# Last routed feed-forward: slots given per pass of 512 tokens, from tables of fixed size, instead of from one ranking of all 2048 tokens

## The chip, the cores and the metric

The kernel runs on one core of one Trainium2 chip. The metric is the device time of one launch in microseconds (us), the median of several runs. Beside it stands a profiled execution, from which the trace comes: for each of the engines PE (TensorE), DVE (VectorE), ACT (ScalarE), POOL (GpSimd) and SP (SyncE, which only issues DMAs here) it has every instruction with its start, its duration and what ended the idle time before it.

## The reference

A two-layer perceiver block on `x` of 64 x 32 tokens of width 256 (2048 rows). Each layer is cross attention, self attention and a routed feed-forward, each added to `x` after a layer norm. The change is about the last of the six steps:

```python
x = hidden_states.reshape(-1, h)                 # 2048 rows of 256, layer norm done
probs = jax.nn.softmax(x @ gate_w.T, axis=-1)    # 8 experts
topw, sel = jax.lax.top_k(probs, 2)
topw = topw / jnp.sum(topw, axis=-1, keepdims=True)
...
gate, up = gu[..., :F], gu[..., F:]              # F = 1024, gu = x @ gate_up_w[e]
hact = up * jax.nn.gelu(gate, approximate=False)
out = sum over the two chosen experts of topw * (hact @ down_w[e])
```

and, before it, `x = x + attn(layernorm(x))`, a self attention with 16 heads whose softmax runs over the heads.

## The kernel before

Rows are held as 16 tiles of 128 rows (`TILES`); a pass (`TPC` = 4 tiles, 512 rows) is the unit in which the attentions and the routers work, so there are 4 passes (`PASSES`). `X` is the residual in SBUF; each row has four spare words behind it (`XE1` = 260), for two weights, the first expert's number and the row's number, so that a row carries its routing data with it (1040 bytes).

The last two steps are `small_attentions` (tag L1, some 127 us, written out pass by pass, no loop) and `routed_ffn1`. The second has three blocks, and between blocks all engines meet at a barrier.

*Block 1* (layer norm and logits, four passes, L1719 to L1813). SP issues small tables (L1733 to L1735), stores all of `X` into `out` (L1736, since the results are later added to it), loads row numbers (L1739, L1740), writes zeros over the 39 slot tiles of `x_slots` in HBM (L1742; 5.19 MB) and over 128 spare rows of `out` (L1744), and issues the weights of experts 0 and 1. The other engines do for each pass: moments (DVE L144, L148), the inverse deviation (POOL L166, L168), the shift (DVE L154), the normalised rows (ACT L185), their transposes (PE L1759), copies out of PSUM (DVE L1782), logits (PE L1766), and POOL copies the normalised rows over `X` (L1809), once the store of `X` has landed.

*Block 2* (routing, L1838 to L1933), for all 16 tiles at once. DVE finds the two best experts of each row (L1859, L1862), one-hot vectors and their sum (L1867, L1872); PE counts, for each row, the rows before it in its tile with the same expert, and all of the tile (L1924, L1925); DVE sums over tiles (L1886), from the totals gets the number of slot tiles of each expert (L1888 to L1892) and where each expert begins (L1894), and only then the slot of each row (L1896 to L1906). The slots of an expert follow each other, each expert begins at a new tile of 128. POOL then issues 32 indirect DMAs (L1932), 16 tiles times 2 choices, each of which scatters 128 rows of 1040 bytes to their slots in HBM, and waits for all of them. SP meanwhile issues the weights of experts 2 to 6. One expert's weights are 3.15 MB: `in_ffn_gu`, 2 MB in runs of 8 KB, and `in_ffn_d`, 1 MB in runs of 1 KB. The routing's temporaries lie where expert 7's weights will be (`carve`).

*Block 3* (experts, L1950 to the end). 39 slot tiles (`SLOT_TILES`) are computed in order, whatever the routing: SP loads slot tile t+1 from HBM (L1981) while PE works on tile t: transposes (L1994), gate and up products (L2004), transposes of the hidden rows (L2014), down product (L2027). DVE scales the result (L2122) and POOL adds it to `out` by an indirect DMA (L2074). Tiles 0 and 1 are written out, the rest is a loop over pairs. Expert 7's weights are issued behind slot tiles 0 and 1. PE waits for all of experts 0 to 6 before tile 0.

What sets the order: each engine runs its own program in the order it is written, DMAs of SP go through one queue in the order they are issued, POOL's indirect DMAs through another, and both are served by the same 16 DMA engines.

## Time and profile before

| | us |
|---|---|
| median of 3 runs (1839.18 to 1842.52) | 1839.97 |
| the profiled execution's own time | 1849.83 |
| its span, first to last instruction | 1848.1 |
| self attention of layer 1, from its first instruction to its last | 1139.9 to 1265.7 |
| blocks 1 and 2 of the last feed-forward | 1266.7 to some 1360 |
| block 3, from PE's first instruction to the end of the span | 1366.0 to 1848.1 |
| PE busy over the span | 1555.2 (84%) |
| mean granted TensorE clock, as a share of full speed | 0.919 |

Times in the trace are us from the start of the span. A row of the timeline reads: start, duration, engine, line, operation, output <- inputs, shapes, count, and in brackets the idle time of the engine just before and what ended it. "SPq" is an instruction with which SP issues a DMA; it is long when SP can't hand the DMA over yet. Rows that are merged (x4, x8) have the duration of all of them together.

### The profile page before, as it was taken

Reading aid. Unit: us, or ns where it says so; the run is one execution under the profiler, and the core shown is the slowest. Engines: PE = TensorE matmul, PEld = TensorE weight load, DVE = VectorE, ACT = ScalarE, POOL = GpSimd, SP = SyncE. Lnnn points to the kernel's source line nnn. Section 1 sums busy time; section 2 is a strip of 40 time slices with the busy share of each in tenths; the row PEclk is TensorE's granted clock in tenths of the full one; section 3 lists DMA queues with packets and bytes.
Section 4 is the critical chain, followed back from the end, with each engine's and each line's share of the span. In section 5 each row is a group of like instructions: output and inputs, shape, how many; then the busy total and the mean of one; then the engine's idle time right before and its main releaser. Section 6 shows DMA issues by size and latency. Waiting matters only on the chain. (4 is left out here: it accounts for less than half of the span.)

```text
span 1848.1 us, 35986 instructions
## 1 busy us (share of the span) xinstructions
PE 1555.2 (84%) x12194; PEld 1144.2 (62%) x12195; DVE 937.8 (51%) x2527; ACT 749.3 (41%) x1657; POOL 608.5 (33%) x606
## 2 busy tenths in 40 slices
PE   6998752958999999999999997875149999999997
PEld 3665441746878888887878785554115555555554
DVE  3677733446767667575757573684302222222222
ACT  4655320335666666666666663551001111111111
POOL 3567413553524243333424241453421111111111
PEclk9999955878999999999999998995569999999999
DMA  4000065742312121221212121005961111111111
GB/s 125 26 3 2 2 171 193 236 144 69 86 36 81 43 71 51 63 57 57 64 49 71 43 72 30 2 3 171 399 244 23 23 20 23 23 23 20 23 23 12
DMA packets 118503, 132.74 MB, mean 72 GB/s; under 512 B 18565, under 2 KB 111749, under 8 KB 116357
## 3 DMA queue, kind: packets, MB, share of 16 engines
q1 hardware_dynamic: 108180, 113.63, 20.6%
q0 software_dynamic: 10224, 17.78, 4.3%
q8 instruction: 64, 1.05, 0.2%
q14 instruction: 35, 0.28, 0.1%
HBM read 99.87 MB, written 31.50 MB: 71 GB/s over the span
## 5 line engine op out<-in xcount | busy, mean ns | idle before, releaser
L1301 PE MATMUL L1x_pS<-L1x_ctx_t_parts,L1x_queries_to_context 128*128 128x258 f32 x1536 | 212.0, 288 | 13.2 <-DVE L1x_probs L1534 12.2
L1301 PEld LDWEIGHTS L1x_pS<-L1x_ctx_t_parts,L1x_queries_to_context 128*128 128x128 f32 x1536 | 197.2, 191 | 19.3 <-DVE L1x_probs L1534 8.6
L1301 PE MATMUL L1x_pM<-L1x_qt_parts,L1x_ctx_parts 128*128 128x512 f32 x768 | 196.6, 405 | 14.2 <-DVE L1x_qt_parts L1523 12.7
L1642 POOL TENSOR_TENSOR L1x_ctx_t_parts<-L1x_ctx_t,L1x_ctx_t_parts 128x514 fp32r<-128x514 f32 x64 | 76.8, 1199 | 388.5 <-ACT L1x_ctx_t_parts L1600 388.5
L2074 POOL DMA_INDIRECT out<-L1fe_y,L1fe_rows x39 | 60.8, 1559 | 424.4 <-DVE L1fe_y L2122 403.2
L2056 ACT ACTIVATE all_x<-L1fe_pG 128x512 f32<-128x512 f32 x78 | 46.6, 597 | 333.6 <-PE L1fe_pG L2004 333.6
L1301 PEld LDWEIGHTS L1x_pM<-L1x_qt_parts,L1x_ctx_parts 128*128 128x128 f32 x768 | 140.3, 188 | 54.6 <-DVE L1x_qt_parts L1523 17.6
L1613 ACT ACTIVATE L1x_pS<-L1x_pS,L1x_neg_max 128x257 f32<-128x257 f32 x256 | 114.8, 449 | 100.6 <-DVE L1x_neg_max L1516 94.0
L2027 PE MATMUL L1fe_pY<-L1f_w_experts,all_x 128*128 x624 | 146.5, 388 | 9.3 <-ACT all_x L2064 9.2
L2004 PE MATMUL L1fe_pG<-L1f_w_experts,all_x 128*128 x312 | 148.6, 599 | 1.2 <-DVE all_x L2084 1.2
L2004 PE MATMUL L1fe_pU<-L1f_w_experts,all_x 128*128 x312 | 147.7, 596 | 0.0
L2115 DVE COPY all_x<-L1fe_pH 128x512 f32<-128x512 f32 x39 | 26.9, 691 | 225.0 <-PE L1fe_pH L2014 225.0
L2027 PEld LDWEIGHTS L1fe_pY<-L1f_w_experts,all_x 128*128 128x128 f32 x624 | 116.5, 192 | 32.9 <-issue 18.3
L1523 DVE TENSOR_TENSOR L1x_qt_parts<-L1x_pA,L1x_qt_parts 128x512 fp32r<-128x512 f32 x128 | 87.1, 686 | 72.6 <-ACT L1x_qt_parts L1572 72.6
L1516 DVE TENSOR_REDUCE L1x_neg_max<-L1x_pS 128x1 f32<-128x257 f32 x256 | 106.0, 418 | 26.9 <-PE L1x_pS L1301 26.9
L1534 DVE TENSOR_SCALAR L1x_probs<-L1x_pS,L1x_recips 128x256 f32<-128x256 f32 x256 | 112.1, 480 | 5.2 <-DVE L1x_recips L1530 0.2
L2004 PEld LDWEIGHTS L1fe_pU<-L1f_w_experts,all_x 128*128 128x128 f32 x312 | 56.9, 191 | 78.8 <-issue 78.7
L1633 POOL TENSOR_TENSOR L1x_ctx_parts<-L1x_ctx,L1x_ctx_parts 128x512 fp32r<-128x512 f32 x64 | 81.8, 1278 | 51.6 <-ACT L1x_ctx_parts L1606 51.6
L2004 PEld LDWEIGHTS L1fe_pG<-L1f_w_experts,all_x 128*128 128x128 f32 x312 | 59.6, 192 | 60.3 <-issue 58.4
L716 POOL TENSOR_TENSOR L_s<-L_s,L_mx 128x512 f32<-128x512 f32 x48 | 53.2, 1126 | 115.9 <-DVE L_mx L578 115.3
L1474 DVE SCALAR_TENSOR_TENSOR L1x_queries_to_context<-L1x_pS,L1x_queries_to_context 128x256 fp32r<-128x256 f32 x160 | 56.9, 414 | 62.9 <-ACT L1x_queries_to_context L1558 61.9
L1649 POOL TENSOR_TENSOR L1x_ctx<-L1x_ctx,L1x_ctx_last_rows 128x512 f32<-128x512 f32 x64 | 82.5, 1290 | 0.0
(250 smaller groups left out, 2915.9 us busy)
## 6 DMA issues: line engine op xcount, KB each, us to landing
L1x_ctx_t<-in_ctxT SPq DMA_DIRECT2D x64, 257.0 KB, 2.7
L1x_ctx<-in_ctx SPq DMA_DIRECT2D x64, 256.0 KB, 2.8
L1f_w_experts<-in_ffn_gu SPq DMA_DIRECT2D x8, 2048.0 KB, 18.8
L1x_ctx_last_rows<-in_ctx_last SPq DMA_DIRECT2D x64, 128.0 KB, 3.0
L1f_w_experts<-in_ffn_d SPq DMA_DIRECT2D x8, 1024.0 KB, 16.2
x_slots<-L0fr_zeros SPq DMA_DIRECT2D x1, 6168.0 KB, 27.9
L0fe_xs<-x_slots SPq DMA_DIRECT2D x24, 257.0 KB, 3.3
L0f_w_experts<-in_ffn_w SPq DMA_DIRECT2D x4, 1540.0 KB, 17.5
```

Of the source, the lines that this page charges most:

```text
L1301: mm = nc.tensor.matmul(out, lhs(x), rhs(y), start=(first and n == 0), stop=(last and n == len(PARTS) - 1))
L1474: ins = nc.vector.scalar_tensor_tensor(out=Gr[:, 1, m, :, h * L:(h + 1) * L], in0=src, scalar=XD ** -0.5, in1=Gr[:, 0, m, :, h * L:(h + 1) ...
L1516: nc.vector.tensor_reduce(NM[:, i, t:t + 1], pS[t][:, 0:SK], AX.X, ALU.max, negate=True).then_inc(s_nm, 1)
L1523: nc.vector.tensor_tensor(PTr[:, 1, k, :], pA[k][:, :], PTr[:, 0, k, :].bitcast(F32), ALU.subtract).then_inc(s_plo, 1)
L1534: nc.vector.tensor_scalar(PRv[:, i, t, :], pS[t][:, 0:KT * P], RC[:, i, t:t + 1], None, ALU.mult).then_inc(s_p, 1)
L1613: nc.scalar.activation(pS[t][:, 0:SK], pS[t][:, 0:SK], ACT.Exp, bias=NM[:, i, t:t + 1], accum_out=SM[:, i, t:t + 1]).then_inc(s_e, 1)
L1633: nc.gpsimd.tensor_tensor(CXr[:, i, 1], CX[:, i, :, :], CXr[:, i, 0].bitcast(F32), ALU.subtract).then_inc(s_cxl, 1)
L1642: nc.gpsimd.tensor_tensor(CTr[:, i, 1, :, 0:SK], CT[:, :, :], CTr[:, i, 0, :, 0:SK].bitcast(F32), ALU.subtract).then_inc(s_ctl, 1)
L1649: nc.gpsimd.tensor_tensor(CX[:, i, :, :], CX[:, i, :, :], CL[:, i, :].unsqueeze(1).to_broadcast([P, KT, D]), ALU.subtract).then_inc(s_cxd, 1)
L2004: mm = nc.tensor.matmul(bank[n][:, :], XST[:, i, k, :], W[:, bass.ds(e * WE + (k * 2 * F1 + off + n * 512), 512)], start=(k == 0), stop=(k ...
L2027: mm = nc.tensor.matmul(pY[:, :], HT[:, f, :], W[:, bass.ds(e * WE + (GU + f * D), D)], start=(f == 0), stop=(f == FT1 - 1))
L2074: pool.indirect_dma_start(out, bass.IndirectOffsetOnAxis(ap=ID[:, t:t + 1], axis=0), Y[:, t % 2, :], None, bounds_check=P + TOK - 1, oob_i ...
```

## The change

1. A class `SlotTables` holds the small tables and is made before the self attention. Their loads, the zeroing and the store of `X` move into the SP program of the self attention: the tables and the zeros behind that attention's own weights, the store of each pass of `X` when the pass has been updated (`s_x`). POOL writes the source of the zeros (`ZR`, 128 x 1040) at the start of that block.
2. Slots are sparse: `x_slots` has 160 tiles (`VT_TILES`) and expert e begins at row 2048 e, so that a row's slot is `first_row` + the count so far + its rank, and needs no totals. The area to zero grows from 39 to 160 tiles, 21.3 MB.
3. Blocks 1 and 2 are one block. The layer norm runs for pass 0 and then for passes 1 to 3 together; ACT writes the normalised rows into `X` itself and copies the transposes out of PSUM. For each pass DVE runs `route`, `weights` and `slots`, PE `turn`, `logits` and `ranks`, and POOL issues the pass's 8 scatters when its slots are known. The tables that tell PE which expert a slot tile has, and now SP in which of the 160 tiles it lies (`T32`), follow the last pass.
4. SP issues experts 0 to 6 at the start of this block, with nothing ahead of them.
5. Block 3 reads the place of each slot tile from `T32` into a register, has 8 tiles written out, and PE waits for expert t before tile t (t < 8).

```diff
+                    if slots is not None:
+                        slots.begin(sp, ZR)
+                        for c, (dst, rows_of_x) in enumerate(slots.stores):
+                            sp.wait_ge(s_x, (c + 1) * TPC)
+                            sp.dma_start(dst, rows_of_x).then_inc(slots.x_stored[c], 16)
...
+    def begin(self, sp, zeros):
+        for dst, src in self.loads:
+            sp.dma_start(dst, src).then_inc(self.loaded, 16)
+        sp.wait_ge(self.made, 1)
+        sp.dma_start(self.xs.rearrange("(t p r) d -> p t (r d)", p=P, r=4),
+                     zeros[:, :].unsqueeze(1).to_broadcast([P, VT_TILES // 4, 4 * XE1])).then_inc(self.zeroed, 16)
+        sp.dma_start(self.out[0:P, :], zeros[:, 0:D]).then_inc(self.zeroed, 16)
...
+                    moments(0, TPC)
+                    shift(1, 0, TPC)
+                    moments(TPC, TILES)
...
+                    shift(2, TPC, TILES)
+                    for c in range(PASSES):
+                        route(c)
+                        weights(c)
+                        slots(c)
-                    step(nc.vector.scalar_tensor_tensor(
-                        out=BS[:, :, :], in0=TB[:, 0:NE1].unsqueeze(1).to_broadcast([P, TILES, NE1]), scalar=float(P),
-                        in1=CP[:, 0:TILES, :], op0=ALU.mult, op1=ALU.add))
-                    step(nc.vector.tensor_tensor(SL[:, :, :], pR[:, :, :], BS[:, :, :], ALU.add))
...
+                    turn(0)
+                    for c in range(PASSES):
+                        logits(c)
+                        if c + 1 < PASSES:
+                            turn(c + 1)
+                        ranks(c)
...
+                    for c in range(PASSES):
+                        norm(c)
+                        across(c)
+                        if c > 0:
+                            exps(c - 1)
...
-                    pool.wait_ge(s_pos, 1)
-                    for t in range(TILES):
-                        for i in range(TOP):
+                    pool.wait_ge(pre.zeroed, 32)
+                    for c in range(PASSES):
+                        pool.wait_ge(s_wt, c + 1)
+                        pool.wait_ge(s_pos, c + 1)
+                        for t in range(c * TPC, c * TPC + TPC):
+                            for i in range(TOP):
...
                         wait(sp, s_ws, t - 1)
-                        sp.dma_start(XS[:, i, :], xs.rearrange("(t p) d -> p t d", p=P)[:, bass.ds(t, 1), :]
+                        tile = sp.value_load(T32[0:1, bass.ds(t, 1)], min_val=0, max_val=VT_TILES - 1)
+                        sp.dma_start(XS[:, i, :], xs.rearrange("(t p) d -> p t d", p=P)[:, bass.ds(tile, 1), :]
...
+                        if isinstance(t, int) and t < NE1:
+                            pe.wait_ge(s_we[t], 32)
-                    pe.wait_ge(s_we, NWE - 32)
```

On SP, before, from the end of the self attention on (names: output <- input, then the shape; `L1f_w_experts` holds the experts, and in block 1 the temporaries too):

```order
L341 DMA L_odd<-in_odd 128x1
L335 UNCONDITIONAL_BRANCH
L1731 UNCONDITIONAL_BRANCH
L1733 DMA L1f_w_experts<-in_ffn_rT 128x2x8
L1734 DMA L1f_w_experts<-in_before 128x128
L1735 DMA L1f_w_experts<-in_iota 128x8
L1736 DMA out<-all_x 128x16x256
L1739 DMA all_x<-in_row_no 128x16x1
L1740 DMA L1f_partition_no<-in_partition_no 128x1
L1742 DMA x_slots<-L1f_w_experts 128x39x260
L1744 DMA out<-L1f_w_experts 128x256
L1707 DMA L1f_w_experts<-in_ffn_gu 128x2x2048
```

The same place on SP now (the attention's last weight is again `L_odd`; L1802 begins the merged block):

```order
L342 DMA L_odd<-in_odd 128x1
...
L1715 DMA all_x<-in_row_no 128x16x1
L1715 DMA L1s_partition_no<-in_partition_no 128x1
L1717 DMA x_slots<-L_zeros 128x40x1040
L1719 DMA out<-L_zeros 128x256
L358 DMA out<-all_x 128x4x256 x4
L336 UNCONDITIONAL_BRANCH
L1802 UNCONDITIONAL_BRANCH
L1750 DMA L1f_w_experts<-in_ffn_gu 128x2x2048
```

Everything that stood between the attention and the first expert's weights now stands inside the attention's block; between the branch of the new block and the weights nothing is left.

On DVE, before, the end of the routing (`L1f_slots` is what POOL waits for):

```order
L1886 TENSOR_TENSOR L1f_w_experts<-L1f_w_experts,L1fr_pC 128x8 x16
L1888 TENSOR_TENSOR L1f_w_experts<-L1f_w_experts 128x8x15
L1891 TENSOR_REDUCE L1f_w_experts<-L1f_w_experts 128x8
L1892 TENSOR_SCALAR L1f_w_experts<-L1f_w_experts 128x8
L1894 TENSOR_TENSOR L1f_w_experts<-L1f_w_experts 128x1 x8
L1896 SCALAR_TENSOR_TENSOR L1f_w_experts<-L1f_w_experts 128x128
L1899 TENSOR_TENSOR L1f_w_experts<-L1fr_pR,L1f_w_experts 128x128
L1901 TENSOR_TENSOR L1f_w_experts<-L1f_w_experts 128x128 x2
L1904 TENSOR_REDUCE L1f_w_experts<-L1f_w_experts 128x16 x2
L1906 CAST L1f_slots<-L1f_w_experts 128x32
```

and now the end of pass 0 and the beginning of pass 1 on the same engine:

```order
L1894 TENSOR_TENSOR all_x<-L1f_w_experts,all_x 128x4
L1901 TENSOR_TENSOR L1f_w_experts<-L1f_w_experts,L1fr_pC 128x8 x4
L1902 TENSOR_TENSOR L1f_w_experts<-L1fr_pC,L1f_w_experts 128x32
L1906 TENSOR_TENSOR L1f_w_experts<-L1f_w_experts 128x32 x2
L1909 TENSOR_REDUCE L1f_w_experts<-L1f_w_experts 128x4 x2
L1911 CAST L1f_slots<-L1f_w_experts 128x2x4
L1868 COPY L1f_w_experts<-L1fr_pL 128x32
L1871 MAX L1f_w_experts<-L1f_w_experts 128x8 x4
```

The slots of four tiles are known before the logits of the next four are looked at, and the steps on the totals have gone behind the last pass.

## Rows read from the trace of the kernel before

**Rows 1.** Stretches: length, busy us by engine, PEclk, DMA share, GB/s

```profile
1268.00:1302.00 34.00, 22.90 (x96) 18.58 (x96) 12.35 (x50) 8.31 (x16) 11.03 (x24) 0.50 1.03 328
1302.00:1317.00 15.00, 1.22 (x4) 0.93 (x4) 12.59 (x112) 0.22 (x1) 0.44 (x1) 0.50 1.05 390
1317.00:1357.00 40.00, 0.00 (x0) 0.00 (x0) 0.26 (x2) 0.00 (x0) 30.39 (x32) 0.50 1.03 404
```

**Rows 2.** Timeline, from the last routing step to PE's first work on experts

```profile
1316.09 0.18 DVE L1906 CAST L1f_slots<-L1f_w_experts 128x32 uint32<-128x32 f32 x1
...
1316.56 1.06 POOL L1932 DMA_INDIRECT x_slots<-all_x,L1f_slots  x1 [19.99 <-DVE L1f_slots L1906]
...
1355.88 0.96 POOL L1932 DMA_INDIRECT x_slots<-all_x,L1f_slots  x1 [0.30 <-issue]
1363.69 0.82 SPq L1981 DMA_DIRECT2D all_x<-x_slots  x2
...
1365.98 0.66 PE L1994 MATMUL L1fe_pX<-all_ident,all_x 128*128 128x128 f32 x2 [57.22 <-DMA all_x<-x_slots]
```

**Rows 3.** DMA, 1268 to 1366: GB/s in 40 slices; by queue packets, MB, share

```profile
GB/s 217 340 328 177 350 337 337 334 332 284 391 418 354 405 421 367 366 418 393 365 412 419 374 396 422 420 393 384 420 423 409 378 415 421 416 380 365 25 0 139
...
q1 hardware_dynamic: 19343, 29.88, 85.9%
q0 software_dynamic: 1536, 4.26, 11.2%
```

**Rows 4.** Timeline, the first pass of the last router, and SP's store beside it

```profile
1268.10 0.43 SPq L1736 DMA_DIRECT2D out<-all_x  x1
...
1269.13 1.02 POOL L168 TENSOR_TENSOR L1f_w_experts<-L1f_w_experts,all_mhalf 128x4 f32<-128x4 f32 x1
...
1270.38 2.08 ACT L185 ACTIVATE L1f_w_experts<-all_x,L1f_w_experts 128x256 f32<-128x256 f32 x4 [12.09 <-DVE L1f_w_experts L154]
...
1271.12 2.07 PE L1759 MATMUL L1fl_pT<-all_ident,L1f_w_experts 128*128 128x128 f32 x8 [6.20 <-ACT L1f_w_experts L185]
...
1274.44 1.39 DVE L144 BATCH_NORM_STATS2 L1f_w_experts<-all_x 128x6 f32 x4
...
1274.57 3.58 PE L1766 MATMUL L1fl_pL<-L1f_w_experts 128*128 128x8 f32 x16 [1.38 <-DVE L1f_w_experts L1782]
```

**Rows 5.** POOL's groups by form: busy us, mean ns, idle

```profile
L168 POOL TENSOR_TENSOR L1x_ln_rstd<-L1x_ln_var_eps,all_mhalf 128x2 f32<-128x2 f32 x8 | 5.7, 713 | 0.6
```

**Rows 6.** Timeline, the router of layer 0, which works pass by pass

```profile
255.65 1.04 ACT L986 COPY L0fr_xt<-L0fr_pT 128x512 f32<-128x512 f32 x2
...
260.41 0.29 DVE L903 TENSOR_TENSOR L0fr_logits<-L0fr_pL,L0fr_router_b 128x128 f32<-128x128 f32 x1 [5.04 <-PE L0fr_pL L869]
...
262.23 0.68 DVE L913 TENSOR_SCALAR L0fr_onehot<-L0fr_iota,L0fr_idx 128x32 f32<-128x32 f32 x4
...
272.23 0.84 DVE L921 TENSOR_TENSOR L0fr_counted<-L0fr_counted,L0fr_pC 128x32 f32<-128x32 f32 x4
```

**Rows 7.** Timeline, an indirect DMA of layer 0 beside a long DVE operation

```profile
397.13 2.29 DVE L1133 TENSOR_TENSOR L1w_wk_parts<-L1w_mixed_context,L1w_wk_parts 128x2048 fp32r<-128x2048 f32 x1 [7.04 <-ACT L1w_wk_parts L1157]
397.32 2.94 POOL L1166 DMA_INDIRECT y_rows<-L0fe_y,L0fe_rows  x1 [0.30 <-issue]
```

**Rows 8.** DMA issues: KB each, median us from issue to landing

```profile
x_slots<-L0fr_zeros SPq DMA_DIRECT2D x1, 6168.0 KB, 27.9
...
x_slots<-L1f_w_experts SPq DMA_DIRECT2D x1, 5070.0 KB, 18.8
```

**Rows 9.** Timeline, the layer-1 self attention: POOL's start, last weight, a gap of PE

```profile
1141.80 0.20 POOL L166 TENSOR_TENSOR L_ln_var_eps<-L_ln_mean_var,all_eps 128x4 f32<-128x4 f32 x1 [29.03 <-DVE L_ln_mean_var L148]
...
1144.82 0.43 SPq L341 DMA_DIRECT2D L_odd<-in_odd  x1
...
1255.58 1.04 PE L431 MATMUL L_psR<-L_probs_t,L_v 32*32 32x64 f32 x57 [1.20 <-issue]
```

**Rows 10.** Timeline, the last addition to the output

```profile
1840.50 1.56 POOL L2074 DMA_INDIRECT out<-L1fe_y,L1fe_rows  x1 [6.75 <-DVE L1fe_y L2122]
```

More of the change, by code:

```diff
@@ L282, in small_attentions @@
         OT = sb("o_t", [P, KT, CH])
+        ZR = sb("zeros", [P, 4 * XE1]) if slots is not None else None
         ln = layer_norm_buffers(a)
@@ L763, in steps @@
                         add_bias(n)
+                if slots is not None:
+                    nc.gpsimd.memset(ZR[:, :], 0.0).then_inc(slots.made, 1)
                 layer_norm_pool(nc, pool, 0, s, ln)
@@ L1688, in routed_ffn1 @@
         X = XP[:, :, 0:D]
-        DW, W1, E0, RN = (XP[:, :, D + n] for n in range(4))
+        DW, W1, E0 = (XP[:, :, D + n] for n in range(3))
         GU, WE = KT * 2 * F1, KT * 2 * F1 + FT1 * D
@@ L1871, in _, with moments @@
-                    step(ins)
-                    nc.vector.tensor_tensor(CN[:, :, :], OH[:, 0], OH[:, 1], ALU.add).then_inc(s_cn, 1)
-                    nc.vector.memset(CP[:, 0, :], 0.0)
-                    step(nc.vector.memset(TB[:, 0:1], 0.0))
+                        ins.then_inc(s_step, 1)
+                        dve.wait_ge(s_step, count[0])
+                    def moments(first, last):
+                        for t in range(first, last):
+                            nc.vector.bn_stats(ST[:, t, :], X[:, t, :]).then_inc(s_st, 1)
+                        dve.wait_ge(s_st, last)
+                        take_wait(nc, g)
+                        for t in range(first, last):
+                            nc.vector.bn_aggr(MV[:, t, :], ST[:, t, :]).then_inc(s_mv, 1)
@@ new lines, in slots @@
+                    def slots(c):
+                        dve.wait_ge(s_rk, c + 1)
+                        for t in range(TPC):
+                            n = c * TPC + t
+                            step(nc.vector.tensor_tensor(CP[:, n + 1, :], CP[:, n, :], pC[c % 2][:, 1, t, :], ALU.add))
+                        nc.vector.tensor_tensor(SL[:, own(c), :], pC[c % 2][:, 0], CP[:, own(c), :], ALU.add
+                                                ).then_inc(s_rd, 1)
+                        dve.wait_ge(s_rd, c + 1)
+                        for i in range(TOP):
+                            ins = nc.vector.tensor_tensor(SX[:, i, own(c)], SL[:, own(c), :], OH[:, i, own(c)], ALU.mult)
+                        step(ins)
+                        for i in range(TOP):
+                            ins = nc.vector.tensor_reduce(PF[:, i, own(c)], SX[:, i, own(c)], AX.X, ALU.add)
+                        step(ins)
+                        nc.vector.tensor_copy(POS[:, :, own(c)], PF[:, :, own(c)]).then_inc(s_pos, 1)
@@ L1919, in _, with norm @@
-                    nc.scalar.activation(EX[:, :], DF[:, :], ACT.Exp).then_inc(s_ex, 1)
-                @block.tensor
-                def _(pe):
-                    pe.wait_ge(s_cn, 1)
-                    nc.tensor.matmul(pR[:, :, :], TRI[:, :], CN[:, :, :], start=True, stop=True)
-                    nc.tensor.matmul(pC[:, :, :], ONE[:, :], CN[:, :, :], start=True, stop=True).then_inc(s_rk, 1)
+                    def norm(c):
+                        act.wait_ge(s_nb, 1 if c == 0 else 2)
+                        act.wait_ge(pre.x_stored[c], 16)
+                        for t in range(c * TPC, c * TPC + TPC):
+                            nc.scalar.activation(X[:, t, :], X[:, t, :], ACT.Identity, bias=NB[:, t:t + 1],
+                                                 scale=RS[:, t:t + 1]).then_inc(s_xn, 1)
@@ new lines, in across, with exps @@
+                    def across(c):
+                        act.wait_ge(s_xt, c + 1)
+                        wait(act, s_lg, c - 1)
+                        for k in range(KT):
+                            nc.scalar.copy(XT[c % 2][:, k, :], pT[c % 2][k][:, :]).then_inc(s_xte, 1)
+                    def exps(c):
+                        act.wait_ge(s_df, c + 1)
+                        nc.scalar.activation(EX[:, own(c)], DF[:, own(c)], ACT.Exp).then_inc(s_ex, 1)
+                    for c in range(PASSES):
[3 more added lines that the diff above has]
+                            exps(c - 1)
@@ L1963, in tiles @@
             def tiles(eng, step, drain, between=lambda: None):
-                step(0, 0)
-                step(1, 1)
-                between()
-                with eng.Fori(1, NT_ // 2) as j:
+                for t in range(NE1):
+                    step(t, t % 2)
+                    if t == 1:
+                        between()
+                with eng.Fori(NE1 // 2, NT_ // 2) as j:
                     step(j * 2, 0)
```

305 lines of the change are left out of this document (151 added, 154 removed).

## The prediction

> **What bounds the kernel now.** I read the stretches first. From 1268 to 1357 the DMA engines are full (share 1.03 to 1.05) and PE is nearly idle, above all in the last 55 us, at half clock [rows 1]. Then the timeline at the end of this: the slots are known at 1316.3, POOL issues 32 scatters, one each 1.268 us ((1355.88 - 1316.56)/31), ends at 1356.84, the first slot tile's load is issued at 1363.69 and PE begins at 1365.98, after 57.22 us without work [rows 2]. From there to the end PE is the bound, tile after tile, and no tile's work is changed. So the stretch from 1266 to 1366 is what the change can shorten, and two chains share it nearly to the end: POOL's (routing, then 40 us of scatters) and the DMA engines' (34 MB, from about 1268.9 to 1358.6 [rows 3]: of the slices of 2.45 us the one that ends at 1358.6 still has 365 GB/s, the next 25). Either alone would have kept PE waiting; the change has to shorten both.
>
> **POOL's chain, step by step.** In the trace the first pass of the router is normalised by ACT from 1270.38 to 1272.46, transposed until 1273.19 [rows 4]. Now ACT copies two banks, 1.04 [rows 6], to 1274.3, and PE needs 3.58 for the logits [rows 4]: 1277.9. Meanwhile DVE does the moments of 12 tiles, three times 1.39 [rows 4] and some 1.1 for the aggregates, to about 1275.7. POOL's power takes 0.71 for 2 columns and 1.02 for 4 [rows 4, 5], so 0.155 a column and 2.3 for 12; with the addition before it, 1278.2, and the shift 1278.4. So the big norm, not the logits, lets DVE begin `route(0)`. The same steps on 4 tiles took layer 0's router 2.5 (260.41 to 262.23 + 0.68) [rows 6]: 1280.8. The weights of pass 0 wait for an exponential that stands on ACT behind pass 1: norm 2.1, transposes 0.7 behind it, copies 1.04, exponential 0.25, so 1282.6. Then four small steps and some ten more for the slots, at 0.21 each (0.84 for four [rows 6]) about 0.85 and 2.0: 1285.4, and 0.3 until POOL starts, as at 1316.27 to 1316.56 [rows 2]. Two corrections: SP has one store to issue between the last update of `X` and the barrier, 0.43 [rows 4]. First scatter: **1286.2**, 30.4 earlier than before. Each further pass takes DVE, PE and ACT some 6 us against the 10.1 us of POOL's 8 scatters, so POOL runs through: 31 x 1.268 + 0.96, to 1326.5. The tables for block 3 follow the last pass on DVE, done near 1310, hidden behind the scatters.
>
> **What DVE does to the scatters.** They now run beside DVE work. The one place where that is seen is [rows 7]: a scatter that begins 0.19 after a DVE operation with two SBUF inputs takes 2.94 instead of 0.96, which is the rest of that operation, 2.10, and less than 0.1 more 0.96. In the new block such operations after the first scatter are some 21 in passes 1 to 3 and 13 in the tail, all of 0.16 to 0.45, together about 6.5 us. If each of them held POOL for its full length the scatters would end 6.5 later; if POOL is held only when a scatter's start falls into one (6.5 of 40 us, so 5 scatters of 32, each by half an operation) 0.5. A gain is excluded. I take 0.5: 1326.9. The Trainium skill (GPSIMD Engine Reference, Key points) says that GpSimd shares its SBUF interfaces with VectorE and contends with instructions that have two SBUF inputs; the trace agrees (2.94 against 0.96), and by that rule at its hardest this would be the rival below with 6.5.
>
> **From the last scatter to PE.** Before, 6.85 from the end of the last scatter's issue to the tile load's (1356.84 to 1363.69) [rows 2], with the queue of experts just running out. Now experts are still queued, so the last scatters land later; 0 to 3 us, I take 1.4 (about one scatter more). The load of the slot's place into a register on SP is not in this trace; nearest are register operations of well under 0.1, and I put 0.1 to it, 1 at most. Tile load issued: 1335.3. It took 2.15 to land, then 0.14 [rows 2]: PE at 1337.6.
>
> **The DMA engines' chain.** Seven experts are 22.0 MB, the scatters 4.26 [rows 3], the last pass's store 0.52: 26.8 MB. Gone from here are the zeros (5.2), the other stores (1.6) and the tables. Rate: 404 GB/s with scatters and experts together, 390 with experts alone [rows 1]. They begin some 0.9 earlier than before, at 1268.0, as only one store is ahead of them: 1268.0 + 26.8/0.400 = 1335.0; at 390 1336.7, at 360, a tenth less, 1342.4. The tile load goes through the same queue as the experts, behind the last of them; by 1335.3 that queue is as good as empty. So both chains meet again, at **1337.5**, and I take that: **28.5** less than 1365.98.
>
> **The parts that moved into the attention.** The zeros grow from 5.2 to 21.3 MB. They are issued behind the attention's last weight (1144.82 [rows 9]) and seven tables, near 1150. The two fills of the trace made 226 and 276 GB/s (6.3 MB in 27.9, 5.2 in 18.8 [rows 8]), so 94 or 77 us: done by 1227 to 1244, where the attention ends at 1265.7 and POOL asks at 1286. The stores of passes 0 to 2 follow in 1.5 us each. POOL's memset of 1040 words falls where POOL waits for the first moments, until 1141.80 [rows 9], 1.9 us after the block begins; at 1 to 2 ns a word, an estimate, it takes 1 to 2, so at most a few tenths come out. So this is costed at nothing, and its cover is the attention's empty DMA queue. The engines beside it: ACT's normalising takes 2.08 for 4 in the full DMA stretch [rows 4], the same as elsewhere. The Trainium skill (Trainium Architecture — The Big Picture, What this means for kernel authors) has it that engine lanes and DMA ports of SBUF can't contend; the trace agrees with that 2.08, and the sum is the same by both. What may suffer is the fetching of instructions, of which the attention has long straight code (rivals).
>
> **Block 3.** Tiles have the same work. Six more tiles are written out; before, pairs in and out of the loop followed at the same pace, so nothing. PE's first 7 us stay at half clock, since it is idle before as before.
>
> **The end.** `SlotTables` frees its semaphores at the very end, one more clearing with a barrier: POOL has 4 there instead of 3. The last addition is issued until 1842.06 [rows 10], and its landing and three such clearings fill the 6.0 us to the end, 1848.1; so one costs at most 2. I take 1.0, bounds 0 and 2.
>
> **Sum.** -28.5 + 1.0 = -27.5. The profiled execution (1849.83) would be 1822.3; it stood 9.9 above the median, and the change takes the same us from both: 1839.97 - 27.5 = **1812.5**.
>
> **Rivals.**
> *Code comes late during the fill.* PE has gaps in the attention that nothing but issue explains, such as 1.20 us at 1255.58 [rows 9], with the DMA engines empty. If the fill, 80 us with full DMA engines, stretches or adds eight such gaps, 5 to 10 us are lost: 1817 to 1822. For it: a fill with 4 KB runs, and straight code. Against: layer 0's router ran its straight code beside a full DMA queue and each of its waits has an engine as its end [rows 6]. 0.12.
> *DVE holds POOL* by the rule above: 6.5 - 0.5 later, PE at 1343.5, 1818.5. 0.08.
> *The DMA engines are slower than now* with nothing but experts and scatters, at 360: 1342.4 and one more for the tile load behind them, 6 later than I have it, 1818.5. 0.07.
> *The fill is slow.* It decides from the point where it is unfinished at 1286, that is below 21.3/136 = 156 GB/s, and makes the kernel slower than before if it takes over 136 + 27.5 us, below 130 GB/s; at 120 it would end at 1327, PE would begin at 1378, and the time be 1853. The lowest slice with zeros in it is 177 [rows 3], the means are 226 and 276, so 0.03.
> *The passes don't overlap:* something in the chain of pass 0 waits for all passes, and the scatters begin some 15 later; then only the removed steps count and the time is 1827. The order of the instructions speaks against it. 0.03.
>
> **How the numbers follow.** Forecast 0.67, own range 1809 (POOL's chain 2 us shorter, nothing at the end) to 1816 (DMA at 390, the tile load behind it, 1.4 in the landing doubled). With the three rivals of 0.12, 0.08 and 0.07, most of which lie below 1820, a range of 1808.5 to 1820 holds 8 in 10. Faster by over 0.2% (3.7 us, about what a measurement of this kernel can tell from no change): 0.96. Slower 0.03, within 0.2% 0.01.
>
> **What would show it.** In the profile of the changed kernel: first scatter at 1286 +- 2 and a spacing of 1.27 to 1.3; DMA share full from 1268 to about 1335 and PE's first transpose at 1337 +- 2, with a DMA as its releaser; the fill done by 1245; attention from 1139.9 to 1265.7 as before; block 3 as long as before, 482 + 1. Wrong would be: gaps of PE in the attention, scatters of over 1.1 us, or a tile load that waits much longer than 2.15 to land.

## The result, and the profile after

The changed kernel took 1827.74 us, the median of 6 runs (1822.33 to 1830.17). The kernel before, with three more runs beside these, stands at 1844.78; the ratio is 0.9907 with a 95% interval of 0.9889 to 0.9925, or 17.2 us less (13.8 to 20.5). The forecast was 27.5 less and 1812.5, and its range ended at 1820. Two things lie between. The attention in front became 7.2 us longer, which is the larger part and the subject of what follows. And the kernel before itself took 5 us more in its later runs than in the three that the forecast started from (its median is 1844.78 to 1847.26 in every set of runs since, 1839.97 then), which belongs to no step.

I measured each kernel's profile in three stretches: the attention (from its first row statistics on DVE to the end of its last update of `X`), from there to PE's first work on experts, and from there to the end.

| us | before | predicted change | after | change |
|---|---|---|---|---|
| profiled execution | 1849.83 | -27.5 | 1827.62 | -22.2 |
| start of the attention | 1139.89 | 0 | 1136.72 | -3.2 |
| attention | 125.83 | 0 | 133.07 | +7.2 |
| last `X` update to PE on experts | 100.26 | -28.5 | 72.75 | -27.5 |
| PE on experts to the end | 482.12 | +1.0 | 483.26 | +1.1 |

The start isn't the change's: over the 14 profiles of this case it lies between 1131.0 and 1140.8, and in all but two of them the code in front of it is the same. Without it the profiles say 7.2 - 27.5 + 1.1 = -19.2.

First the part that was forecast well. Timelines of POOL, SP and PE after; the columns are start, duration, engine, line and operation, and in brackets the idle time before and what ended it.

```profile
1290.11 1.04 POOL L1997 DMA_INDIRECT x_slots<-all_x,L1f_slots  x1 [7.80 <-DVE L1f_slots L1911]
...
1311.73 1.16 POOL L1997 DMA_INDIRECT x_slots<-all_x,L1f_slots  x1 [0.30 <-issue]
...
1329.62 0.96 POOL L1997 DMA_INDIRECT x_slots<-all_x,L1f_slots  x1 [0.30 <-issue]
```

```profile
1340.34 1.51 SPq L2048 DMA_DIRECT2D all_x<-x_slots  x2
```

```profile
1342.54 0.69 PE L2061 MATMUL L1fe_pX<-all_ident,all_x 128*128 128x128 f32 x2 [35.82 <-DMA all_x<-x_slots]
```

They answer to [rows 2]. The first scatter starts 20.32 after the last `X` update (it was 50.84); the 32 of them take 40.47 (40.28); the tile load is issued 9.76 after the last scatter's end (6.85); PE starts 2.20 later (2.29).

Then the part that was not: the attention. Two stretches of 16 us of it, at the same distance from its start, before and after; the columns are those of [rows 1].

```profile
1187.89:1203.89 16.00, 15.96 (x247) 10.24 (x234) 13.65 (x29) 7.67 (x15) 6.70 (x8) 1.00 0.01 2
1203.89:1219.89 16.00, 12.97 (x419) 10.58 (x420) 11.36 (x21) 9.46 (x18) 8.87 (x9) 1.00 0.02 4
```

```profile
1184.72:1200.72 16.00, 9.50 (x241) 7.55 (x235) 7.51 (x13) 3.90 (x8) 3.76 (x3) 0.79 1.02 392
1200.72:1216.72 16.00, 14.58 (x234) 8.94 (x233) 12.12 (x27) 10.65 (x18) 10.63 (x13) 1.00 0.27 97
```

From 48 to 64 us of the attention PE works 9.50 in place of 15.96 of 16 us, all engines with it, and the granted clock is 0.79 in place of 1.00, while the DMA engines are full with the zeros (share 1.02, 392 GB/s). PE's own rows at that place, before and after:

```profile
1190.06 2.34 PE L449 MATMUL L_psS<-L_k_of_heads,L_q_t 64*32 64x128 f32 x128
...
1191.31 0.82 PEld L449 LDWEIGHTS L_psS<-L_k_of_heads,L_q_t 64*32 64x32 f32 x57 [0.23 <-issue]
```

```profile
1187.79 0.79 PE L437 MATMUL L_psR<-L_probs_t,L_v 32*32 32x64 f32 x56 [1.18 <-issue]
1188.51 1.29 PE L455 MATMUL L_psS<-L_k_of_heads,L_q_t 64*32 64x128 f32 x70
1195.13 1.94 PE L455 MATMUL L_psS<-L_k_of_heads,L_q_t 64*32 64x128 f32 x58 [5.33 <-issue]
```

The 128 small matmuls of the scores ran through before. Now they stop after 70 for 5.33 us, and no engine and no transfer of data is named as what ended it, only issue. Before, the weight loads have a hitch of 0.23 at the very same instruction, the 57th from the end. The queue q8 tells the rest. It is one of two that the profile calls `instruction` (the other, q14, moves 8 KB at a time), and in this part it moves one packet of 16 KB at a time: before at 29, 44, 49 and 52 us of the attention, after at 33, 48, 56 and 63. The third of them, before (1188.89 to 1189.89) and after (1192.72 to 1193.72):

```profile
q8 instruction: 1, 0.02, 6.0%
```

```profile
q1 hardware_dynamic: 91, 0.38, 99.2%
q8 instruction: 1, 0.02, 5.5%
```

The packet itself takes as long as before, about 0.9 us of one engine (6.0% and 5.5% of 16), but it comes 7 us later in the attention, and PE goes on 1.4 to 1.5 us behind its end in both profiles. So I read it that the code is asked for, stands behind zeros, and PE uses up what it has; when it is asked for, the trace doesn't say.

Two things in the single packets of the trace bear that reading out. In the fourteen profiles of this case, all 45 stops of PE in this attention that are put down to issue and last 0.9 us or more end 1.1 to 1.6 us behind the end of a q8 packet, with the fill and without it. And where PE runs through its small matmuls, the packets follow each other by 3.6 to 4.7 us in the kernel before (44.3, 49.0, 52.6 us of the attention), but by 5.6 to 7.4 us beside a fill (48.6, 56.0, 63.2 in the changed kernel; 47.9, 54.4, 60.0 in the kernel before with the fill alone, which is among the experiments below).

The fill itself was much faster than forecast, in the DMA issues of after (KB each, us to landing):

```profile
x_slots<-L_zeros SPq DMA_DIRECT2D x1, 20800.0 KB, 56.0
```

That is 380 GB/s by its landing, not the 226 to 276 of [rows 8]. (The 20800 KB are of 1024 bytes, so 21.3 MB; the expectations below call the same store 20.8 MB.)

### The profile page after: what moved, and what is told of

Its sections match the earlier page's. It is cut to its first block and busy times, and to the rows that moved or that the text cites. A ratio compares the mean times of both kernels' runs of the same rounds, so it can differ in the third digit from the quotient of the medians.

```text
span 1825.8 us, 35955 instructions
## 1 busy us (share of the span) xinstructions
PE 1556.2 (85%) x12206; PEld 1146.3 (63%) x12207; DVE 939.9 (51%) x2566; ACT 753.6 (41%) x1668; POOL 602.5 (33%) x589
## 5 line engine op out<-in xcount | busy, mean ns | idle before, releaser
L1309 PE MATMUL L1x_pS<-L1x_ctx_t_parts,L1x_queries_to_context 128*128 128x258 f32 x1536 | 212.3, 288 | 13.2 <-DVE L1x_probs L1542 12.2
L2183 DVE COPY all_x<-L1fe_pH 128x512 f32<-128x512 f32 x39 | 26.9, 691 | 226.1 <-PE L1fe_pH L2081 226.1
L2071 PEld LDWEIGHTS L1fe_pU<-L1f_w_experts,all_x 128*128 128x128 f32 x312 | 57.4, 191 | 80.3 <-issue 79.5
```

The lines of the kernel that those rows point to most:

```text
L1309: mm = nc.tensor.matmul(out, lhs(x), rhs(y), start=(first and n == 0), stop=(last and n == len(PARTS) - 1))
L2071: mm = nc.tensor.matmul(bank[n][:, :], XST[:, i, k, :], W[:, bass.ds(e * WE + (k * 2 * F1 + off + n * 512), 512)], start=(k == 0), stop=(k ...
```

## Experiments

Each was profiled and timed beside the kernel before on the same chip; ratios are to that kernel, with 95% intervals. The stretches of all of them are in one table at the end of this section.

**The changed kernel again.** No edit.

> The changed kernel once more, so that it and the four experiments beside it share one chip and the runs of the kernel before. Both theories: 17 us faster than the kernel before (0.9889 to 0.9925 of it so far). In the profile the last attention, from its first row statistics to its last update of X, lasts 133.1 us against 125.8 before, with one PE gap of some 5 us near 1195 that stands beside full DMA engines.

Measured: 1827.05, ratio 0.9882 (0.9863 to 0.9900), attention 133.05, one gap of 5.33 at 58 us of it, 72.70 to PE. The profile repeats itself to 0.1 in both stretches. The two ratios give -17 and -22, and the -19.2 of the profiles lies between them.

**The kernel before, with the fill alone.**

```
+ ZR = sb("zeros", [P, 4 * (D + 4)])
...
+ sp.wait_ge(s_made, 1)
+ sp.dma_start(fill.rearrange("(t p r) d -> p t (r d)", p=P, r=4),
+              ZR[:, :].unsqueeze(1).to_broadcast([P, 40, 4 * (D + 4)])).then_inc(s_filled, 16)
+ sp.wait_ge(s_filled, 16)
```

> The kernel before with nothing changed but one dummy store of the same 20.8 MB of zeros, in the same runs of 4160 bytes, to a tensor that nobody reads, from the start of the last attention. Theory A (the fill fills the DMA engines and the engines' code comes late behind it): the attention grows by 5 to 8 us, PE shows issue gaps between 1185 and 1205 that the kernel before lacks, and the whole is 5 to 8 us slower than the kernel before. Rival B (the attention is longer for another reason: the small tables loaded in it, the four stores of X, another layout of the code): the attention stays at 125.8 us, 0 to 1 us slower in all.

Measured: 1853.33 against 1845.88 on that chip, ratio 1.0036 (1.0018 to 1.0054), or 6.6 us slower. Attention 132.77, with PE's gap at the same place:

```profile
1194.08 1.94 PE L457 MATMUL L_psS<-L_k_of_heads,L_q_t 64*32 64x128 f32 x58 [4.51 <-issue]
```

Everything behind the attention is as before (100.28, 482.19). So the fill alone makes the 7 us (132.77 - 125.83 = 6.9); rival B falls.

**The fill in runs of 1040 bytes.**

```
- ZR = sb("zeros", [P, 4 * XE1])
+ ZR = sb("zeros", [P, XE1])
...
- sp.dma_start(self.xs.rearrange("(t p r) d -> p t (r d)", p=P, r=4),
-              zeros[:, :].unsqueeze(1).to_broadcast([P, VT_TILES // 4, 4 * XE1])).then_inc(self.zeroed, 16)
+ sp.dma_start(self.xs.rearrange("(t p) d -> p t d", p=P),
+              zeros[:, :].unsqueeze(1).to_broadcast([P, VT_TILES, XE1])).then_inc(self.zeroed, 16)
```

> The changed kernel with the fill in runs of 1040 bytes in place of 4160, the same bytes. Theory A1 (a code fetch waits behind the bytes that stand in the queues, at a full rate): the fill still goes at near 390 GB/s and the gaps stay, within 1 us of the changed kernel. Theory A2 (a code fetch takes turns with the fill run by run, so that its price goes with the length of a run): the 5.3 us gap shrinks to 1 to 3 us and the total falls by 2 to 5 us, though the fill itself lasts 77 to 94 us at the 226 to 276 GB/s that earlier fills with such runs had. Rival B: no difference.

Measured: 1830.88, ratio 0.9906 (0.9890 to 0.9922), attention 132.75, the gap 4.78. The fill took 65.1 us in place of 56.0. The gap hardly depends on the length of a run, so A2 falls. (The median is 3.8 above the changed kernel's, but none of that is in the three stretches: 132.75, 72.83 and 483.28. In its profile the attention starts 4.5 later.)

**The fill in the cross attention's loop.** 32 stores of 650 KB, one behind the loads of every second batch on SP, in the stage from 475 to 1135 us. The zeros tile is half as wide, since no more SBUF is free there.

```
+ ZR = sb("zeros_x", [P, XE1 // 2])
...
+ if b % 2 == 1:
+     sp.wait_ge(slots.made_x, 1)
+     sp.dma_start(slots.xs.rearrange("(u p t) d -> p u (t d)", p=P, t=FILL)
+                  [:, bass.ds(c * (XB // 2) + b // 2, 1)].rearrange(
+                      "p u (m e) -> p (u m) e", e=XE1 // 2),
+                  ZR[:, :].unsqueeze(1).to_broadcast([P, 2 * FILL, XE1 // 2])).then_inc(slots.filled, 16)
```

> The changed kernel with the fill taken out of the last attention and put into the loop of the layer's cross attention: 32 stores of 650 KB, one in every second batch, with 520-byte pieces in SBUF. That stage is a loop, whose code is fetched once. Theory A: the attention is back at 125 to 127 us, the cross attention (64 batches at under a fifth of the DMA engines) loses 0 to 1.5 us, and the total is 5 to 7 us below the changed kernel. Rival B: the attention stays at 133 us and the total within 1 us. Rival C (the 650 KB stand before the next batch's context in the same queue and PE waits): the cross attention is 3 to 20 us longer and eats the gain.

Measured: 1819.73, ratio 0.9843 (0.9821 to 0.9865), 7.2 us below the changed kernel on the same chip. The cross attention's middle, 475 to 1135, before and in this kernel:

```profile
475.00:1135.00 660.00, 633.14 (x4301) 533.32 (x4300) 441.32 (x1122) 411.59 (x1017) 231.96 (x201) 1.00 0.20 57
```

```profile
475.00:1135.00 660.00, 631.44 (x4281) 530.99 (x4279) 438.74 (x1114) 408.18 (x1008) 228.48 (x199) 1.00 0.39 86
```

The DMA share doubles from 0.20 to 0.39, and the fill costs nothing there: from PE's first to its last instruction the cross attention takes 719.4 us here and 719.2 in the run with three edits, 719.6 to 722.0 in the twelve profiles without stores in it. Rival C falls. That the stage is a loop whose code is there already shows in q8: in the kernel before it moves no packet between 588.0 and 1047.6. The attention lasted 128.82, not the 125.8 of before, with none of the large gaps. The remaining 3.0 stand beside the clock: from 32 to 48 us of the attention the granted clock is 0.80 here and 0.89 before, from 64 to 80 us 0.89 and 1.00. The run with three edits, below, has the same attention in 126.47, with 0.89 in both stretches, so the two runs differ in the first alone; I did not find what decides it. By the profile the attention gives back 4.2 us and the cross attention is 2 us shorter than in the changed kernel; the 7.2 us of the medians are therefore not the attention alone.

**The scatters held until all passes have their slots.**

```
- for c in range(PASSES):
-     pool.wait_ge(s_wt, c + 1)
-     pool.wait_ge(s_pos, c + 1)
+ pool.wait_ge(s_wt, PASSES)
+ pool.wait_ge(s_pos, PASSES)
+ for c in range(PASSES):
```

> The changed kernel with the scatters of all passes held until the last pass has its slots, nothing else changed. Theory (the scatters' chain sets the end of this stage, and starting it pass by pass is what the change gained): the first scatter starts 44.6 us after the attention's last bn_stats phase has its X, that is 18.8 us later than the changed kernel's, and the wait from the last X update to PE's first expert work grows from 72.7 us. By how much tells what the ends of the scatters wait for: 18.8 us more if a landing has a fixed price, and about 16 us more if the landing of the last scatter gets shorter (from 9.8 us to the 6.9 us of the kernel before) because the experts' loads are through by then. Total 15 to 19 us above the changed kernel. Rival (the experts' loads in the DMA engines set the end, scatters ride along): up to 10 us more only.

Measured: 1839.70, ratio 0.9961 (0.9948 to 0.9973), 10 to 15 us above the changed kernel by its two ratios, where 15 to 19 were expected; the profile's 15.7, next, is in that range. In the profile the first scatter starts 39.70 after the last `X` update (19.4 later than in the changed kernel, 18.8 expected), and PE is only 15.7 later, since the last scatter's end to the tile load takes 6.30 and not 9.76:

```profile
1350.72 0.96 POOL L1997 DMA_INDIRECT x_slots<-all_x,L1f_slots  x1 [0.30 <-issue]
```

```profile
1357.98 1.51 SPq L2048 DMA_DIRECT2D all_x<-x_slots  x2
```

The scatters' chain sets the end, as forecast, and its landing depends on what is queued. The single packets of the scatters' queue split it: from the end of the last scatter's issue to its last packet it is 4.8 us in the changed kernel, 2.7 before and 1.1 here, and from there to the tile load's issue 5.0, 4.1 and 5.2. Of the 27.5 us that the change took out of this stretch, 15.7 come from starting the scatters pass by pass; the other 11.8 are in this kernel too and belong to the rest of the change (shorter ranking, no zeros and fewer stores in the stage), which no run takes apart.

**The first tile's place fixed.**

```
+ if is_first(t):
+     sp.dma_start(XS[:, i, :], xs[0:P, :]).then_inc(s_xs[i], 16)
+ else:
      tile = sp.value_load(T32[0:1, bass.ds(t, 1)], min_val=0, max_val=VT_TILES - 1)
```

> The changed kernel with the first tile's rows loaded from a fixed place (the first expert's first tile is always tile 0), so that SP reads no register between the routing's end and the first load; later tiles as before. Theory: the step from the last scatter's end to the tile load's issue falls from 9.76 us by 0.9 to 1.0 us, and the stretch from the last X update to PE's first expert work from 72.7 to 71.8 us; in the total this is within the noise (0 to -1.5 us). Rival (SP's register work lay beside the code that the block fetches anyway): no change in that stretch.

Measured: 1825.03, ratio 0.9889 (0.9864 to 0.9914); last scatter's end to tile load 8.91 for 9.76 and 9.97, last update to PE 71.74 for 72.75 and 72.70. So the register that SP loads cost 1.0 us on the path. It is the 0.9 to 1.1 by which the way from the last scatter's last packet to the tile load is longer than before (4.1 here, as before).

**Four experts up front, four late.** In the changed kernel seven are up front and one is late.

```
- for e in range(NE1 - 1):
+ for e in range(UP_FRONT):
      load_expert(sp, e)
...
+ if isinstance(t, int) and 1 <= t <= NE1 - UP_FRONT:
+     load_expert(sp, UP_FRONT + t - 1)
```

> The changed kernel with only the first four experts loaded during the routing, the other four one by one behind the loads of tiles 1 to 4. 9.2 MB less stand in the DMA queues during the scatters. Theory (the last scatters land late behind the experts' bytes, 9.76 us from the last scatter's end to the tile load): the landing is back near 2.5 to 4 us, the tile load is issued 2.5 to 5 us earlier, PE starts 2.5 to 5 us earlier, and the expert loop's 483 us grow by 0 to 1 us; total 2 to 5 us below the changed kernel. Rival (the landing and the barrier cost that much anyway): the stretch of 72.7 us stays within 0.5 us, and the total too. Second rival (the late loads stand before a tile's load or a store's landing): the expert loop grows by 2 us or more.

Measured: last scatter's end to tile load 6.09, last update to PE 68.89, that is 3.8 less, and 483.56 behind it, 0.2 to 0.3 more. All 32 scatters of both kernels, from issue to landing, after and here:

```profile
DMA to landing us min/median/max: 5.7/6.2/6.6
```

```profile
DMA to landing us min/median/max: 2.4/2.9/6.6
```

The landing was late because of the experts' bytes: the last scatter's last packet comes 1.1 us behind the end of its issue here and 4.8 in the changed kernel, and the way from there to the tile load is 5.0 in both. The total is 1826.99, ratio 0.9890 (0.9867 to 0.9913); its runs go from 1818.14 to 1828.50, so that 3.8 us are shown by the profile and not by the median.

**Fill in the cross attention, first tile fixed, four experts late.**

> The changed kernel with three edits together: the fill in the cross attention's loop, the first tile's place fixed, four experts loaded late. If the terms add up: 7 us (the fill, as its own run gave) + 1 us + 2 to 5 us below the changed kernel, near 1815 us where the changed kernel takes 1827; if the landing costs the same whatever is queued, 8 us below it (1819). In the profile: the attention 126 to 129 us, and 67 to 70 us from the last X update to PE's first expert work.

Measured: 1817.05 (1815.06 to 1818.75), ratio 0.9843 (0.9824 to 0.9862), attention 126.47, 68.11 to PE, 484.04 behind it. By the profile 10.5 us less than the changed kernel in these three stretches together (678.6 for 689.1), by the medians 10.0 less (1827.05, on another chip), by the ratios 7 to 12. That beats both kernels, but the ratio is that of the run with the fill moved alone, so the medians don't show the other two edits.

**The fill in eight stores within the attention.**

```
+ for t in range(TPC):
+     if t % 2 == 0:
+         sp.wait_ge(s_p, c * TPC + t + 1)
+         slots.zero(sp, ZR, c * 2 + t // 2, 8)
```

> The changed kernel with the fill cut into eight stores of 2.6 MB, two in each pass of the attention, each behind a tile's finished probabilities, so that the DMA engines rest between them (8 x 6.8 us of 127). Theory (a code fetch that is asked for while the fill runs arrives 4 to 7 us late, and PE stops where it uses up what it has): the number of fetches that meet a store falls to under half and none waits behind more than one store; the attention costs 0 to 4 us over the 125.8 to 128.8 us it has without a fill, total 3 to 7 us below the changed kernel. Rival (the delay is the same wherever a fetch meets a store, and more stores meet more fetches): 133 us or more.

Measured: 1847.65, ratio 1.0000 (0.9983 to 1.0017): the whole gain of the change is gone. I expected 0 to 4 us over an attention without a fill and got 152.71, 27 more than before; the rival's 133 or more came. Both stores of a pass are issued together (at 1176.6, 1208.8, 1238.8 and 1268.9), and beside each such pair of 5.3 MB PE stops twice, at the last once. The last five of the seven stops:

```profile
1217.80 0.69 PE L444 MATMUL L_psR<-L_probs_t,L_v 32*32 32x64 f32 x46 [2.71 <-issue]
...
1225.03 3.63 PE L462 MATMUL L_psS<-L_k_of_heads,L_q_t 64*32 64x128 f32 x117 [3.36 <-issue]
...
1250.47 0.89 PE L444 MATMUL L_psR<-L_probs_t,L_v 32*32 32x64 f32 x39 [3.13 <-issue]
...
1256.79 1.45 PE L462 MATMUL L_psS<-L_k_of_heads,L_q_t 64*32 64x128 f32 x40 [2.94 <-issue]
...
1278.40 1.03 PE L444 MATMUL L_psR<-L_probs_t,L_v 32*32 32x64 f32 x57 [4.65 <-issue]
```

The finished probabilities are just the point from which PE runs its 32x32 and 64x32 matmuls (in the kernel before 384 of them from 42 to 53 us of the attention), and for these the code packets follow each other closely. I had put the stores where a late packet stops PE soonest.

**The single fill, 56 us later.**

```
  sp.dma_start(dst, rows_of_x).then_inc(slots.x_stored[c], 16)
+ if c == 0:
+     slots.fill(sp, ZR)
```

> The changed kernel with the same single fill issued 56 us later, when the first pass's rows of X are stored. In the kernel before, 4 code packets are moved between 29 and 53 us of the attention, and 4 between 68 and 80 us, then 5 more up to 117. Theory of the late code: the gap near 58 us of the attention goes, and gaps of 2 to 6 us appear where the packets of 68 to 117 us are awaited; since there are more of them, the attention is as long as now or longer, 133 to 145 us. Rival (the gap belongs to that place of the program or to the start of the fill): the attention is back at 126 to 129 us.

Measured: 1838.61, ratio 0.9949 (0.9933 to 0.9966), attention 143.87 for the 133 to 145 expected. The gap near 58 us is gone, and four new ones stand beside the fill:

```profile
1214.68 0.69 PE L439 MATMUL L_psR<-L_probs_t,L_v 32*32 32x64 f32 x46 [2.40 <-issue]
...
1221.72 3.63 PE L457 MATMUL L_psS<-L_k_of_heads,L_q_t 64*32 64x128 f32 x117 [3.87 <-issue]
...
1247.51 0.89 PE L439 MATMUL L_psR<-L_probs_t,L_v 32*32 32x64 f32 x39 [3.01 <-issue]
...
1255.20 1.50 PE L457 MATMUL L_psS<-L_k_of_heads,L_q_t 64*32 64x128 f32 x40 [4.31 <-issue]
```

The same store of the same bytes costs 18 us here and 7 there. The gaps go with the fill, at the places where code is fetched, and not with one place of the program: q8's packets come at 72.2, 79.2, 86.1 and 93.1 us of the attention, 7 us apart, where before they came at 68.3, 71.9, 75.7 and 79.5.

**Four stores that keep off the fetches.** 8.5 MB at the start, 4.3 MB behind the stored rows of each of the first three passes.

```
+ if c < PASSES - 1:
+     slots.zero(sp, ZR, 16 + 8 * c, 24 + 8 * c)
```

> The changed kernel with the fill in four stores that keep off the times at which code is fetched: 8.3 MB at the start (11 to 32 us of the attention) and 4.2 MB (10.6 us each) behind the stored rows of passes 1, 2 and 3, that is near 59, 83 and 105 us, where the kernel before moves no code packet for 11 to 14 us. The same bytes in the same runs as in the changed kernel and in the run with eight stores. Theory (what counts is whether a fetch meets a full queue): the gaps go but for one of up to 2 us, the attention lasts 126 to 130 us, total 4 to 7 us below the changed kernel. Rival (any fill inside the attention costs by its bytes or by its number of stores): 133 us or more.

Measured: 1830.88, ratio 0.9914 (0.9898 to 0.9930), attention 139.13. Half of it came as expected: the first store ends before the packets of 44 to 52 us, and the gap there is 0.17. But the later ones took 15.3 us from issue to landing, where I had put 10.6, and met the next packets: gaps of 2.70, 3.11 and 1.49, and 4.88. I had left out that each stands behind the 0.5 MB of its pass's rows in the same queue (4.8 MB at 390 GB/s are 12.2 us) and the time to land. So the expected total was wrong, by the stores' length, and the 139.13 is in the rival's range; against the rival speak the first store, 8.5 MB without a gap, and that the same single store cost 7 or 18 us by its place. That quiet places inside this attention are wide enough for 4.3 MB was not shown.

**The kernel before, profiled again.**

> The kernel before, profiled once more. It tells how far a profile of one and the same kernel repeats itself: both theories expect the attention at 125.8 us, 100.3 us from the last X update to PE's first expert work and 482 us behind it, each within 0.3 us, unless the granted clock falls at another place of the attention, which would make it up to 3 us longer. The start of the attention (1139.9 in the first profile) may move by 3 to 5 us, and that is noise to both.

Measured: 1850.23, attention 126.19, 100.34, 481.68.

All stretches together; the gaps are PE's idle times of 0.15 us and more that are put down to issue and stand in the attention behind 1150, added up.

| kernel | attention | PE's gaps | update to PE | PE to end |
|---|---|---|---|---|
| before, again | 125.83, 126.19 | 2.3, 2.9 | 100.26, 100.34 | 482.12, 481.68 |
| before + fill | 132.77 | 7.3 | 100.28 | 482.19 |
| after, again | 133.07, 133.05 | 9.2, 8.7 | 72.75, 72.70 | 483.26, 483.38 |
| 1040-byte runs | 132.75 | 8.7 | 72.83 | 483.28 |
| fill later | 143.87 | 15.5 | 72.47 | 483.10 |
| eight stores | 152.71 | 22.5 | 72.62 | 483.59 |
| four stores | 139.13 | 12.4 | 72.79 | 483.54 |
| fill in the cross attention | 128.82 | 2.4 | 72.71 | 484.10 |
| three edits | 126.47 | 2.6 | 68.11 | 484.04 |

The attention grows by more than the gaps, most with eight stores (26.9 against 20). One part of that is the clock behind a stop: the granted clock was 0.50 in the 1.9 us behind the 5.33 us and 0.76 in the next 4.9, where it was 1.00 before, and the 16 matmuls of the output projection there took 4.87 us for 3.72.

## Why the prediction was wrong, point by point

- **The step that failed** is in the parts that moved into the attention: "So this is costed at nothing, and its cover is the attention's empty DMA queue." The queue was empty of data, but not unused: it is by those engines that PE's instructions come, and in a full one they come late. Nothing became 7.2. The rival *Code comes late during the fill* had the mechanism, its place, and its price (5 to 10 us, 1817 to 1822), and got 0.12. What weighed against it was layer 0's router [rows 6], straight code beside a full DMA queue. That was the wrong witness: between 234.4 and 278.9 q8 moves no packet at all, so no fetch met that full queue (65 matmuls in the 24 us from 250 to 274, where this attention has 384 in 11). What counts, as I read it, is how fast code is used up. The right rows were PE's own [rows 9]: the gap of 1.20 with empty DMA engines ends 1.25 us behind a q8 packet, so the fetch came just too late even then, and a later one had to lengthen such a gap.
- **The Trainium skill** (Runtime: NRT & Kernel Launch, Instruction fetch mechanics) has it that the sequencer fetches the next block of 16 KB by a DMA queue of its own while it works on the current one, and that crossing a block is "mostly hidden". The traces agree on the packets of 16 KB, and on the hiding while the DMA engines are free (no gap over 1.5 us); beside a fill a block cost up to 5.33 us.
- **The fill's rate.** 226 to 276 GB/s forecast, 380 measured. The fills of [rows 8] were not alone in their queue, or had shorter runs; with 1040-byte runs the same fill still made 65.1 us, or 327 GB/s. The error did no harm to the sum, but "80 us with full DMA engines" in the rival was 56.
- **The first scatter** was forecast 20.5 after the last `X` update (1286.2 - 1265.7) and came at 20.32. The sum of the walk through the routing was right to 0.2 us, in part by luck: the slots were known 19.4 after the update (forecast 19.7) and POOL began 0.9 behind them (forecast 0.3), and of the "two corrections" the text gives only one. The 3.9 by which 1290.11 misses 1286.2 are the attention's lateness (1269.79 for 1265.7).
- **DVE and POOL.** 0.5 forecast, and at its hardest 6.5. The 32 scatters took 40.47 and 40.32 for 40.28 before, with one of 1.16 and the others 0.96 to 1.04: 0.1 to 0.2. At its hardest, the rule of the Trainium skill (GPSIMD Engine Reference, Key points) is far from this. That POOL is held only where it starts into such an operation fits the numbers, but was not tried apart.
- **From the last scatter to the tile load** 6.85 + 1.4 + 0.1 = 8.35 was forecast, 9.76 came. Two terms were too small. The register load, put at 0.1 ("1 at most"), cost 1.0; the register operations of under 0.1 were not the nearest rows, since the trace of the kernel before has PE and DVE load a register from SBUF at 0.29 to 0.60 us each. And the landing in a queue full of experts, put at 1.4 more than before, cost 9.76 - 6.85 - 1.0 = 1.9 more; the run with four experts late shows that it is the experts.
- **The DMA engines' chain.** It was forecast from 1268.0 to 1335.0. The experts' queue was full to some 1339.2, 4.2 later and so as late as the attention, and moved its last packet by 1340.3, just when the tile load was issued (1340.34): the two chains meet, as forecast. What holds the end is the scatters' chain: with 19.4 us later scatters PE was 15.7 later. With fewer bytes it was 3.8 earlier, by the scatters' landing; the tile load itself waited for no expert (its first packet came 1.0 behind its issue, as before). That the DMA engines' chain alone would have kept PE waiting as long isn't shown.
- **The stretch as a whole**: 28.5 forecast, 27.5 measured. **The end**: +1.0 forecast, +1.1 measured, of the size forecast; that it is the semaphores' clearing was not tried.
- **The rest.** *The passes don't overlap* and *the fill is slow* did not come (fill done near 1204, 86 us before it was needed). POOL's memset, put at 1 to 2 us, took 0.96. Of the 15 us between 1812.5 and 1827.74, 7.2 are the attention, 1.1 the shorter gain and the end, 4.8 the kernel before's own later runs, and 2.1 are within the scatter of runs of one kernel (8 us from lowest to highest here).

## What to carry to other kernels

An empty DMA queue is no free cover if an engine beside it runs through straight code of small instructions: look in its rows for gaps that only issue explains, and see whether they end just behind a packet of the `instruction` queue. Here gaps of 1.0 to 1.5 us with idle DMA engines did, and stores beside the attention made stops of 1.5 to 5.3 us. Put bulk transfers beside loops, whose code is there already (here the fill cost nothing beside a loop with 0.20 of the DMA engines in use), and don't cut them into pieces that start just before PE's runs of small matmuls. Where a chain ends with small transfers, what else is queued at that moment is a term of the sum: 9 MB of loads that weren't needed for some 48 us more cost 3.8 us here.

## What was not expected of the hardware

- A wait for code of up to 5.33 us on PE beside full DMA engines, where a packet of code moves in 0.9 us. Every stop of 0.9 us or more ends 1.1 to 1.6 us behind such a packet. It was much the same with runs of 4160 bytes (5.33) and 1040 bytes (4.78).
- One and the same store of 21.3 MB cost 7, 18 or 0 us by its place, in four pieces 13 and in eight 27.
- A register loaded from SBUF on SP and used in a transfer's address cost 1.0 us in front of the transfer.
- The granted clock in one and the same stretch of the attention differs between profiles (0.80 or 0.89, 0.89 or 1.00), and the attention with it by up to 3 us; what decides it stays open.
